# A long convolution's kernel laid out by time with 16 channels side by side, its tables made on the spot, and LayerNorm statistics taken a phase earlier

**Profiler page.** How to read it: one execution, slowest core, us unless ns; L and a number is a source line. 1 busy time by engine, 2 the same in 40 slices (tenths; PEclk the granted TensorE clock), 3 DMA queues, 4 the chain that set the end, 5 groups by cost and what they waited for, 6 DMA issues and landing times. The chain is left out here.

```text
span 4620.9 us, 92328 instructions
## 1 busy us (share of the span) xinstructions
PE 3895.0 (84%) x30123; PEld 3427.8 (74%) x30123; DVE 3382.1 (73%) x6943; ACT 2267.6 (49%) x3901; POOL 1439.7 (31%) x1190
## 2 busy tenths in 40 slices
PE   2499999999999758888888886777688799879997
PEld 0388888888888558888888885555466699869997
DVE  7677777777777589999999987888454666456665
ACT  2266666666666424333433335776566344334332
POOL 0133332333323112222222220000000254458886
PEclk9899999999999869999999997888799899989998
DMA  1466666666666401111111112333899676533321
GB/s 56 119 174 186 188 182 186 181 185 188 181 186 180 117 25 42 48 48 48 41 47 48 48 36 90 109 109 100 271 321 336 195 219 213 168 98 103 96 95 64
DMA packets 675080, 615.40 MB, mean 133 GB/s; under 512 B 35488, under 2 KB 665504, under 8 KB 666784
## 3 DMA queue, kind: packets, MB, share of 16 engines
q1 hardware_dynamic: 670368, 580.48, 42.7%
q10 hardware_dynamic: 4608, 33.56, 1.8%
HBM read 368.80 MB, written 244.06 MB: 133 GB/s over the span
## 5 line engine op out<-in xcount | busy, mean ns | idle before, releaser
L631 DVE TENSOR_REDUCE at_negmax<-at_ps 128x2 f32<-128x512 f32 x1024 | 705.0, 689 | 373.6 <-PE at_ps L429 370.9
L538 ACT ACTIVATE at_probs<-at_ps 128x512 f32<-128x512 f32 x1024 | 615.3, 601 | 504.6 <-PE at_ps L433 504.0
L429 PE MATMUL at_ps<-at_ks,at_qs 96*128 96x256 f32 x2048 | 590.5, 311 | 13.9 <-DMA at_qs<-at_mT 7.0
L433 PE MATMUL at_ps<-at_qs,at_ks 98*128 98x256 f32 x2048 | 536.7, 284 | 1.3 <-ACT at_probs L538 0.7
L429 PEld LDWEIGHTS at_ps<-at_ks,at_qs 96*128 96x128 f32 x2048 | 389.4, 191 | 124.3 <-DVE at_negmax L631 64.3
L2632 POOL TENSOR_TENSOR tm_g_lo<-tm_ge,tm_g_hi 128x512 fp32r<-128x512 f32 x256 | 423.0, 1690 | 73.4 <-DVE tm_g_hi L2676 73.4
L1011 ACT ACTIVATE fp_sg<-fp_ps 128x352 f32<-128x352 f32 x256 | 119.3, 466 | 619.7 <-PE fp_ps L926 619.7
L433 PEld LDWEIGHTS at_ps<-at_qs,at_ks 98*128 98x128 f32 x2048 | 391.2, 192 | 4.0 <-ACT at_probs L538 3.2
L2609 ACT ACTIVATE tm_ge<-tm_ps,tm_b1c 128x512 f32<-128x512 f32 x256 | 176.5, 690 | 293.1 <-PE tm_ps L2568 293.1
L1057 POOL TENSOR_TENSOR fp_xq<-fp_s,fp_nsc 128x512 f32<-128x512 f32 x64 | 68.0, 1063 | 786.5 <-DVE fp_s L1208 786.5
L926 PE MATMUL fp_ps<-fp_gu_hi,fp_xT_hi 128*128 128x352 f32 x1024 | 281.6, 360 | 6.9 <-DVE fp_hx L1218 5.5
(11 more groups left out here) (316 smaller groups left out, 10671.9 us busy)
## 6 DMA issues: line engine op xcount, KB each, us to landing
rows<-at_qk_hi SPq DMA_DIRECT2D x512, 128.0 KB
at_qs<-rows SPq DMA_DIRECT2D x256, 192.0 KB, 3.7
at_ks<-rows SPq DMA_DIRECT2D x256, 192.0 KB, 4.6
rows<-at_qk_lo SPq DMA_DIRECT2D x256, 128.0 KB
xs<-cv_xo SPq DMA_DIRECT2D x16, 2048.0 KB, 9.3
lc_xg<-xs SPq DMA_DIRECT2D x32, 1024.0 KB, 10.6
lc_toep<-kpad SPq DMA_DIRECT2D x32, 1024.0 KB, 7.2
ys<-lc_yo ACTq DMA_DIRECT2D x32, 1024.0 KB, 8.6
```

The costliest lines, as they stand in the source:

```text
L429: return mm(ps[:, h % 2, q * CHUNK:q * CHUNK + CHUNK], qs[0:ROWS, p, h, q * P:q * P + P], ks[0:ROWS, p, h // 2, :], start=True, stop=True)
L433: return mm(ps[:, 2 + h % 2, t * CHUNK:t * CHUNK + CHUNK], ks[0:ROWS + 2, p, h // 2, t * P:t * P + P], qs[0:ROWS + 2, p, h, :], start=True ...
L538: nc.scalar.activation(probs[:, s % RING].rearrange("p t n -> p (t n)"), ps[:, 2 + s % 2, :], ACT.Exp).then_inc(s_exp, 1)
L631: v.tensor_reduce(negmax[:, h, :], ps[:, h % 2, :].rearrange("p (q k) -> p q k", q=QT), AX.X, ALU.max, negate=True).then_inc(s_max, 1)
```

**Old kernel.**

| | before |
|---|---|
| median of 3 runs | 4615.15 us (4611.86 to 4616.99) |
| the profiled execution | 4622.73 us, span 4620.9 us |
| busy over the span | PE 84%, DVE 73%, ACT 49%, POOL 31% |
| 200 to 1500 us (attention), 1300 us | PE busy 1251.8, DVE 944.6, ACT 812.0; granted clock 0.99 |
| 1700 to 2700 us (FP4 MLP), 1000 us | PE busy 877.1, DVE 927.0, ACT 393.9; granted clock 0.93 |
| 3400 to 3500 us (long convolution), 100 us | PE busy 82.0, DVE 51.1, ACT 64.2, POOL 8.5; DMA share 0.98, 334 GB/s; granted clock 0.91 |

**Task.**

```python
x = x + attn(layernorm(x))              # 16 heads, chunks of 256 tokens
x = x + fp4_mlp(layernorm(x))           # blocks of 16 quantised to FP4, gate/up/down, 704 wide
x = x + s4d(layernorm(x))
x = x + ternary_mlp(layernorm(x))

def s4d(hidden_states, ...):            # 512 channels, 8 modes each, L = 1024
    xz = jnp.einsum('bld,ed->bel', hidden_states, W_in)
    x, z = jnp.split(xz, 2, axis=1)
    x = silu(conv4(x) + conv_b)
    dtA = dt[:, None] * A
    Ct = C * (jnp.exp(dtA) - 1.0) / A
    vand = jnp.exp(dtA[:, :, None] * t)
    k = 2.0 * jnp.einsum('hn,hnl->hl', Ct, vand).real
    y = irfft(rfft(x, n=2*L) * rfft(k, n=2*L), n=2*L)[..., :L]      # causal convolution
    y = y + x * D[None, :, None]
    y = y * silu(z)
    return jnp.einsum('bhl,dh->bld', y, W_out)
```

**Change tried.**

- The table phase keeps only the parameters and the zeros. The loop over 32 groups moves into the long convolution phase, four groups ahead of its products: VectorE makes angles and tables, ScalarE the sines and the copies out of PSUM, TensorE the kernel taps and the transposed B table. Those tables no longer pass through DRAM; the kernel taps do.
- `kpad` is laid out by group, time and then channel. The Toeplitz load reads 8 KB in a row for each partition in place of 16 pieces of 512 bytes, and the Toeplitz product's moving operand has a stride of 16 elements.
- The C table is spread over four masks by GpSimd and no longer by ScalarE; the B table is spread by ScalarE and no longer by GpSimd.
- The load of a group's input is cut into two DMAs.
- Attention takes mean and variance of its output on VectorE and keeps them in SBUF. The FP4 MLP reads them there, computes the scale and shift of all tiles once at its start, and drops them from its loop. Four steps of its loop are put in another order.

```diff
+            def y_statistics(c, b, s):
+
+                if s == 0:
+                    dve.wait_ge(s_y, c + 1)
+                    for q in range(QT):
+                        last = v.bn_stats(y_stats[:, q], y[:, b, q])
+                    last.then_inc(s_ys, 1)
+                elif s == 1:
+                    dve.wait_ge(s_ys, c * 2 + 1)
+                    v.memset(hold[:], 0.0)
+                    for q in range(QT):
+                        last = v.bn_aggr(y_mv[:, q], y_stats[:, q])
+                    last.then_inc(s_ys, 1)
+                else:
+                    dve.wait_ge(s_ys, c * 2 + 2)
+                    v.tensor_copy(x1_mv[:, bass.ds(c, 1)].rearrange("p o q n -> p (o q) n"), y_mv[:])
...
                     side_piece(k, p, t, s)
+                    if 3 <= s < 6 and exists(k - 5):
...
                 if exists(t - 1):
                     transpose_h(t - 1, 1 - p, 0)
-                    transpose_h(t - 1, 1 - p, 1)
                 if exists(t + 1):
                     gate_up(t + 1, 1 - p, 2)
                 if exists(t - 1):
+                    transpose_h(t - 1, 1 - p, 1)
                     down(t - 1, 0)
...
-            def normed(c, p):
-                act.wait_ge(s_sh, c + 1)
+            def normed(c, p, turn):
+                act.wait_ge(s_sh, 1)
+                act.wait_ge(s_xl[p], turn * 16 + 16)
                 if later(c, 5):
                     act.wait_ge(s_un, c - 1)
                 for t in range(2):
                     last = nc.scalar.activation(hx[:, 1 - p, XOFF + t * DIM:XOFF + t * DIM + DIM], xl[:, p, t], ACT.Identity,
-                                                bias=shift[:, p, t:t + 1], scale=rstd[:, p, t:t + 1])
+                                                bias=shift[:, t, bass.ds(c, 1)], scale=rstd[:, t, bass.ds(c, 1)])
                 last.then_inc(s_xn, 1)
...
-                if exists(t + 5):
-                    rstds(t + 5, 1 - p)
+            pool.wait_ge(s_mv, 1)
+            nc.gpsimd.tensor_tensor(rstd[:].rearrange("p t c -> p (t c)"), veps[:].rearrange("p t c -> p (t c)"), neg_half[:],
+                                    ALU.pow).then_inc(s_rstd, 1)
...
+            nc.vector.tensor_scalar(veps[:], x1_mv[:, :, :, 1].rearrange("p c t -> p t c"), LN_EPS, None,
+                                    ALU.add).then_inc(s_mv, 1)
...
+            dve.wait_ge(s_rstd, 1)
+            nc.vector.scalar_tensor_tensor(shift[:], x1_mv[:, :, :, 0].rearrange("p c t -> p t c"), -1.0, rstd[:],
+                                           ALU.mult, ALU.mult).then_inc(s_sh, 1)
             dve.wait_ge(s_w, 96)
...
 
             v = nc.vector
 
-            def x_stats(c, p, turn):
-                dve.wait_ge(s_xl[p], turn * 16 + 16)
-                for t in range(2):
-                    last = v.bn_stats(stats[:, t], xl[:, p, t])
...
 
             def step(t, p, turn):
+                if exists(t + 1):
+                    h_made(t + 1, 1 - p, 0)
                 if exists(t) or exists(t + AHEAD):
                     scales_of(t, p)
                     units(t, p)
@@ -1238,23 +1234,17 @@
                 if exists(t - 1):
                     h_low(t - 1, 0)
                 if exists(t + 1):
-                    h_made(t + 1, 1 - p, 0)
                     h_made(t + 1, 1 - p, 1)
                 if exists(t - 2):
                     residual(t - 2, p, turn - 1)
-                if exists(t + 4):
-                    x_shift(t + 4, p)
                 if exists(t) or exists(t + AHEAD):
                     up(t)
-                    down_(t)
                 if exists(t + 1):
                     h_made(t + 1, 1 - p, 2)
                 if exists(t - 1):
                     h_low(t - 1, 1)
-                if exists(t + 5):
-                    x_stats(t + 5, 1 - p, turn + 2 + p)
-                    x_mean(t + 5, 1 - p)
-                    x_variance(t + 5, 1 - p)
+                if exists(t) or exists(t + AHEAD):
+                    down_(t)
                 if exists(t + 1):
                     h_made(t + 1, 1 - p, 3)
...
+
+            def store_kernel(c, p):
+
+                sp.wait_ge(s_ko, c + 1)
+                sp.dma_start(kpad[bass.ds(c, 1), P:, :].rearrange("o t h -> (o t) h"), ko[:, p]).then_inc(s_kst[p], 16)
 
             def load_toeplitz(i, p):
-                sp.dma_start(toep[:, p], bass.AP(tensor=kpad.tensor, offset=1 + i * (GH * 2 * P),
-                                                 ap=[[1, P], [2 * P, GH], [1, P]])).then_inc(s_t[p], 16)
+                sp.dma_start(toep[:, p].rearrange("p t h -> p (t h)"),
+                             bass.AP(tensor=kpad.tensor, offset=GH + i * (GH * 2 * P),
+                                     ap=[[GH, P], [1, P * GH]])).then_inc(s_t[p], 16)
             for i in range(2):
-                load_x(i, i)
-                load_b(i, i)
-                load_c(i, i)
+                for half in range(2):
+                    load_x(i, i, half)
+            for i in range(2):
+                store_kernel(i, i)
+            for i in range(2):
+                sp.wait_ge(s_kst[i], 16)
                 load_toeplitz(i, i)
...
 
             def step(i, n, turn, quarter):
                 p = n % 2
                 if exists(i + XB):
                     sp.wait_ge(s_xc, i * 2 + 2)
-                    load_x(i + XB, n)
+                    load_x(i + XB, n, 0)
                 if exists(i + 2):
-                    sp.wait_ge(s_b32, i + 1)
-                    load_b(i + 2, p)
-                    sp.wait_ge(s_c4, i + 1)
-                    load_c(i + 2, p)
+                    sp.wait_ge(s_kst[p], turn * 16 + 32)
+                if exists(i + XB):
+                    load_x(i + XB, n, 1)
+                if exists(i + 2):
                     sp.wait_ge(s_tm, i + 1)
                     load_toeplitz(i + 2, p)
...
                     for h in range(QUAD):
-                        last = mm(ps[:, q, h * P:h * P + P], xc[:, n % XB, QUAD * q + h, :], toep[:, p, QUAD * q + h, :],
+                        last = mm(ps[:, q, h * P:h * P + P], xc[:, n % XB, QUAD * q + h, :], toep[:, p, :, QUAD * q + h],
...
+            def tables(c, p):
+
+                pe.wait_ge(s_kc, c + 1)
+                if not before(c, 2):
+                    pe.wait_ge(s_b32, c - 1)
+                mm(ps[:, 6 + p, 0:GH], kc[:, p], head_sum[:], start=True, stop=False)
+                mm(ps[:, 6 + p, 0:GH], ident[0:1, :], d_row[:, bass.ds(c * GH, GH)], start=False, stop=True)
+                for k in range(2):
+                    last = nc.tensor.transpose(ps[:, 6 + p, P + k * P:2 * P + k * P], g[:, p, k, :], ident[:])
+                last.then_inc(s_pe, 1)
+
...
-            def spread_c(c, n, turn):
-
-                p = n % 2
-                act.wait_ge(s_c[p], turn * 16 + 16)
+            def sines(c, p):
+                act.wait_ge(s_ang, c + 1)
                 if not before(c, 2):
-                    act.wait_ge(s_y, c - 1)
-                for h in range(QUAD):
-                    last = nc.scalar.activation(c4[:, p, :, h, :], ct[:, p], ACT.Copy, scale=quad_mask[:, h:h + 1])
-                last.then_inc(s_c4, 1)
-
...
+                    act.wait_ge(s_g, c - 1)
+                nc.scalar.activation(sc[:, p], r[:, p], ACT.Sin, scale=TWO_PI).then_inc(s_sc, 1)
+
+            def tables_out(c, p, turn):
+
+                act.wait_ge(s_pe, c + 1)
+                if not before(c, 2):
+                    act.wait_ge(s_kst[p], turn * 16)
+                nc.scalar.copy(ko[:, p], ps[:, 6 + p, 0:GH]).then_inc(s_ko, 1)
+                if not before(c, 2):
+                    act.wait_ge(s_u, c - 1)
+                nc.scalar.copy(b32[:, p].rearrange("p k (h e) -> p k h e", e=40)[:, :, :, 0:MODES],
+                               ps[:, 6 + p, P:3 * P].rearrange("p (k h e) -> p k h e", k=2, e=MODES)).then_inc(s_b32, 1)
...
+            def spread_c(c, n):
 
                 p = n % 2
-                pool.wait_ge(s_b[p], turn * 16 + 16)
+                pool.wait_ge(s_ct, c + 1)
                 if not before(c, 2):
-                    pool.wait_ge(s_u, c - 1)
...
+                    pool.wait_ge(s_y, c - 1)
+                for h in range(QUAD):
+                    last = nc.gpsimd.tensor_tensor(c4[:, p, :, h, :], ct[:, n % XB],
+                                                   quad_mask[:, h:h + 1].unsqueeze(2).to_broadcast([P, 2, P]), ALU.mult)
+                last.then_inc(s_c4, 1)
...
+            def angles(c, p):
+                if not before(c, 2):
+                    dve.wait_ge(s_sc, c - 1)
+                v.tensor_copy(col[:, p, :], prm[:, :, bass.ds(c, 1)].rearrange("p c o -> p (c o)")).then_inc(s_an, 1)
+                dve.wait_ge(s_an, c * 3 + 1)
+                v.tensor_scalar(r[:, p, 1], ramp[:], col[:, p, FREQ:FREQ + 1], None, ALU.mult)
+                v.tensor_scalar(r[:, p, 0], ramp[:], col[:, p, FREQ:FREQ + 1], 0.25, ALU.mult, ALU.add).then_inc(s_an, 1)
```

(142 more changed lines are left out.)

151 lines of the change are left out of this document (44 added, 107 removed).

**After the run.** Run time went down by 3.9%.

| | before | after |
|---|---|---|
| median | 4616.82 us (10 runs) | 4441.52 us (9 runs) |
| ratio after to before | | 0.9614, 95% interval 0.9602 to 0.9626 |
| the profiled execution | 4622.73 us, span 4620.9 us | 4436.86 us, span 4434.9 us |
| tables, up to the first load of attention's weights | 157.6 us | 30.2 us (-127.4) |
| attention, up to the FP4 MLP's first write to its weights | 1445.3 | 1442.9 (-2.4) |

Each stretch is the difference of two start times that the views of tiles give. The stretches sum to 186 us less, the difference of the spans.

What follows compares the result with a forecast made beforehand. It took TensorE (96% busy) to limit attention, VectorE the FP4 MLP and DMA (98%) the long convolution before the change. Its sum, 4615 - 117 + 8 - 78 + 10 + 25, gave 4463 us; it predicted 4455, range 4400 to 4525.

Steps and rivals of the forecast that it cites:

- strided operand: Long convolution: held to 1.9 ns a column, 32 passes take 7.8 us, not 4.1; even odds, 25 us in the sum.
- Its own sum: Whole kernel: 4615 - 117 + 8 - 78 + 10 + 25 = 4463 us, while the time predicted was 4455 us.
- Removing the table loop: Ahead of attention: 32 groups run one after the other, 3.7 us each; about 117 us off the path.
- Attention pays 8 us for the statistics: Attention: 1.4 us of VectorE a chunk, 64 chunks, mostly fits beside TensorE; 8 us allowed, not the 90 of work.
- The FP4 MLP is held by VectorE: FP4 MLP: statistics, mean, variance and shift leave VectorE, 1.5 us a pair; about 90 us off, net 78.
- one large power: FP4 MLP start: a single power over 128x128 delays the weights, estimated at 12 us more.
- The 15.0 us a pair: FP4 MLP loop: TensorE at 15.0 us against 17.1 a pair leaves room for the roughly 90 us saving.
- VectorE's added table work: Long convolution: VectorE's 5.3 us plus the tables' 3.7 and waits make about 10 us a group; no gain left.
- The bound, taken from ScalarE's copy: Long convolution: the 64-byte-stride copy's 1.9 ns an element, applied to TensorE's strided operand, gives 12.5 us a group.
- The longer start: Long convolution start: tables, store, then Toeplitz load come before the products; adds 10 us.
- The chain that the prediction named: Long convolution start: tables, store, then Toeplitz load, given as what makes the start 10 us longer.
- The long runs of the Toeplitz load: Long convolution: with the tables no longer loaded, they relieve DMA, 98% busy at 10 us a group.

**Why the prediction was right in its time and not in all of its steps.**

The median fell from 4616.8 to 4441.5 us; the two profiled executions differ by 186 us. Two stages made the gain. Without the table loop, attention starts 127.4 us earlier. The FP4 MLP got 127.8 us shorter, most of it by the new order of its steps. The long convolution gave 70.7 us back, most of it by the strided operand.

The prediction was 4455 us (4400 to 4525). Its own sum was 4463, and it gave no reason for the 8 us between. The sum had taken off 152 us. It had too little for the savings by 71 us (tables 10, attention 10, FP4 MLP 50) and too little for the costs of the long convolution by 36 us (strided operand 24, start 12). These errors partly cancel, so that the time came out this close is in part luck.

*Removing the table loop takes off 117 us.* It took off 127.4: the 32 groups had started one after the other between 30.2 and 144.4 us with no other phase beside them, and the last group, its stores and a slightly longer set-up went with them. This is half of the 258 us that all stages together saved, and it can be read from one line of the trace. It isn't free: the long convolution, which took the tables in, got 70.7 us longer, the price of the strided operand included.

*Attention pays 8 us for the statistics.* It paid nothing (1445.3 to 1442.9 us). TensorE was 96% busy and VectorE 73%, and the statistics, which added 0.9 us a chunk to VectorE's busy time (1010.8 us over the phase before, 1068.1 changed), fit into its idle time.

*The FP4 MLP is held by VectorE, so taking 1.5 us of statistics a pair off it gives 90 us, less 12 us for one large power.* This is the step that failed, though its sign and rough size came out (127.8 us less). With the statistics gone and the loop's order left as it was, the stretch of the loop's products fell from 1080.3 to 1073.2 us only; with the new order alone, and the statistics kept, it fell to 978.8; with both to 949.5. So the reordering is the main cause of this phase's gain, 101 us of the loop's 131 if it comes first and 124 if it comes second, and the prediction did not price it at all. VectorE's share of 93% had been read as the bound. The waits show VectorE and TensorE going round in one circle. TensorE stood still for 2.1 us a pair (a pair of 128-token tiles, 64 in all) until VectorE had emptied PSUM, VectorE did that only behind its long steps, and those needed TensorE's products of the pair. The statistics sat in the loop at a place where VectorE otherwise waited. In the kernel before (timeline: start us, us), VectorE works through that place with hardly a gap:

```profile
1900.51 0.95 DVE L1223 TENSOR_TENSOR fp_hT_lo<-fp_ps,fp_hT_hi 128x768 fp32r<-128x768 f32 x1
1901.38 0.74 DVE L1146 BATCH_NORM_STATS2 fp_stats<-fp_xl 128x6 f32<-128x256 f32 x2
...
1902.67 0.51 DVE L1218 TENSOR_TENSOR fp_hx<-fp_ps,fp_sg 128x352 f32<-128x352 f32 x1
```

and without the statistics, in the old order, it waits 2 us there for the same product:

```profile
1908.62 0.95 DVE L1217 TENSOR_TENSOR fp_hT_lo<-fp_ps,fp_hT_hi 128x768 fp32r<-128x768 f32 x1
...
1911.60 0.53 DVE L1212 TENSOR_TENSOR fp_hx<-fp_ps,fp_sg 128x352 f32<-128x352 f32 x1 [2.03 <-ACT fp_sg L1029]
```

The gain can be read from TensorE: its idle time fell from 2.1 to 1.0 us a pair, and its busy time from 14.9 to 13.9 us a pair as the granted clock rose from 0.93 to 1.00. Over 64 pairs the two make about 71 and 61 us. The 15.0 us a pair that the prediction took for TensorE's own work thus held time at the lower clock, and the loop now takes 14.9 us a pair in all. Putting back only TensorE's old order, or only VectorE's, in the changed kernel cost the whole gain each time (4568.2 and 4569.0 us, one run each): TensorE then waits at the same place of the loop for one thing or for another, and both waits had to go.

*One large power on GpSimd delays the weights by 12 us.* This held nearly: it took 20.8 us, and VectorE began on the weights 10.5 us later than before. Only 3.4 us of that reached the first product of the hidden layer, because the way from the weights to it got 7.1 us shorter. Of these, VectorE's new order makes about 4 (with it put back, the first product came 79.3 us after the phase's start in place of 75.3); the rest is likely that the statistics no longer stand before the first pair.

*In the long convolution VectorE's added table work makes about 10 us a group, so nothing is gained there.* This held where it could be seen: with a contiguous operand in the changed kernel a group took 9.8 us with VectorE 94% busy, against 10.2 us before (308.1 against 320.6 us for the 32 groups). No run separates the new layout, the tables made on the spot, the exchange of work between ScalarE and GpSimd and the cut of the input's load.

*The strided operand may cost TensorE up to 12.5 us a group; even odds, 25 us.* It cost nearly that: 11.7 us a group. When only this operand was made contiguous in the changed kernel, the stretch from the first to the last Toeplitz product fell by 61 us (369.3 to 308.1) and the kernel from 0.9614 to 0.9486 of the kernel before. Put alone into the kernel before it made the same stretch 32 us longer. The bound, taken from ScalarE's copy at the same stride (1.9 ns an element), was close: TensorE needs 223 ns for 128 columns, 1.74 ns each, against 0.94 contiguous. The term in the sum was mis-sized: by this bound 32 groups pay 80 us (12.5 against 10 us each), even odds make 40, the sum had 25, and the stretch grew by 48.7. The Trainium skill, "SBUF — State Buffer" (Door 1: The DMA port swizzle), says that SBUF has lines of 16 bytes and that each access which crosses into a new line pays a penalty, so that fp32 can be read with a stride of up to 4 elements for free. The trace agrees in that a stride of 16 is not free (223 against 120 ns a pass); no run here tried a stride between.

*The longer start adds 10 us.* It added 22.0 (42.3 us in place of 20.3). The chain that the prediction named, tables, store, then Toeplitz load, was not the longest. The changed kernel's timeline:

```profile
3032.08 3.78 ACT L1957 COPY lc_xc<-lc_xg 128x1024 f32<-128x1024 f32 x2
3032.33 1.38 SPq L1845 DMA_DIRECT2D lc_toep<-kpad  x2
...
3035.91 3.64 PE L1893 MATMUL lc_ps<-lc_xc,lc_b 128*32 128x128 f32 x64 [4.21 <-ACT lc_xc L1957]
```

The Toeplitz loads were issued by 3033.7 us and landed within 6.8 us, some 9 us ahead of the first Toeplitz product at 3049.9. What TensorE waited for was ScalarE's copy of the first group's input. It now stands in ScalarE's program behind the tables of two groups, and these behind the 4.4 us product and the 3.6 us exponential over all groups: TensorE's first product with an input came 28.3 us after the phase's first DMA in place of 9.8. That is 18.5 of the 22 us.

*The long runs of the Toeplitz load and the tables that are no longer loaded relieve DMA.* DMA moved 334 GB/s at a share of 0.98 before (341 for a full share) and 266 at 0.77 after (345). So a run of 8 KB in place of 512 bytes made DMA hardly more efficient. The B and C tables, no longer loaded, were 256 of 3328 KB a group. The larger part of the fall in share is only that a group takes 11.7 us in place of 10.2.

**What to carry to other kernels.**

A layout that makes one DMA contiguous can make TensorE's operand strided; compare both prices at the engine that will be the limit. Here the price an element on another engine at the same stride was a fair guess (1.9 ns against 1.74). An engine that is 93% busy isn't yet the bound: if another engine has a regular gap in the same loop, look for the circle of waits, and expect work taken from the busy one to turn into waits unless it lies on that circle. When an order is changed on two engines together, price the pair: either half can be worth nothing.

**What the runs showed of the hardware.**

The small VectorE operation that scales the maxima took 223 ns before and 879 ns in the changed FP4 loop, with the same shape (means). The timeline of the changed kernel has the reason:

```profile
1808.88 2.74 POOL L1077 TENSOR_TENSOR fp_hq<-fp_s,fp_nsc 128x704 f32<-128x704 f32 x2
...
1810.83 0.87 DVE L1179 TENSOR_SCALAR fp_ri<-fp_nd 128x120 f32<-128x120 f32 x1
```

It ends at 1811.70 us, just after GpSimd's products at 1811.62 us. In the kernel before, the same operation came after GpSimd had finished (1905.51 against 1904.74 us in one pair), and with the new order alone and the statistics kept it did too (213 ns): the statistics stood before it. Only the two changes together bring it beside GpSimd's products. This costs VectorE about 0.65 us a pair, close to half of the 1.45 us that the statistics had taken, and is part of why their removal brought only 29 us under the new order. The Trainium skill, "SBUF — State Buffer" (Who interferes with whom), says that VectorE and GpSimd share a pair of ports, that whoever issues first keeps it for the whole instruction, and that a `tensor_scalar` can enter a mode which needs it; the trace agrees, with 879 against 223 ns and an end within 0.1 us of GpSimd's. In the long convolution the copy of 9 parameters, which now falls beside GpSimd's spreading of the C table, rose from a median of 164 ns to 512 ns.

GpSimd's power took 0.70 us for 128x2 elements, 5.4 us for 128x32 and 20.8 us for 128x128.
